# A graph network layer: rows for the first edge pass gathered in the node pass, half of the claims read back in the first edge pass

**Profile.** How to read it: one execution, slowest core, us unless ns; L and a number is a source line. 1 busy time by engine, 2 the same in 40 slices (tenths; PEclk the granted TensorE clock), 3 DMA queues, 4 the chain that set the end, 5 groups by cost and what they waited for, 6 DMA issues and landing times.

```text
span 2296.2 us, 52946 instructions
## 1 busy us (share of the span) xinstructions
PE 1853.5 (81%) x13930; PEld 1462.3 (64%) x13930; DVE 1822.9 (79%) x8033; ACT 1554.5 (68%) x3485; POOL 1186.5 (52%) x1159
## 2 busy tenths in 40 slices
PE   5979999999999988888577777499998888888200
PEld 3657777777777765566366666388776777777200
DVE  6789999999999855554388888499997999899664
ACT  3768888888888744444376666388886888888200
POOL 2126766555555467777667777533330111112476
PEclk9989999999999999999799999799998999999655
DMA  5674444444444345544456666566664887877785
GB/s 165 242 201 168 157 157 166 149 164 166 156 156 166 125 67 81 79 80 80 65 106 119 121 119 119 108 189 193 198 191 133 278 277 277 281 277 280 245 270 172
DMA packets 195484, 387.11 MB, mean 169 GB/s; under 512 B 50096, under 2 KB 88781, under 8 KB 195366
## 3 DMA queue, kind: packets, MB, share of 16 engines
q1 hardware_dynamic: 122678, 310.43, 39.8%
q0 software_dynamic: 59584, 74.91, 17.7%
q10 hardware_dynamic: 13104, 0.61, 0.7%
HBM read 194.86 MB, written 193.49 MB: 169 GB/s over the span
## 4 chain that ended last, share of the span: by engine, by line
PE 40%; DVE 17%; issue 15%; POOL 12%; DMA 7%; ACT 6%; SPq 1%; DVEq 1%; ACTq 0%; POOLq 0%
PE bank L755 11%; POOL big L483 5%; PE bank L915 4%; PE bank L729 4%; POOL x_tab L494 4%; DVE st L1258 4%; PE bank L718 3%; PE bank L775 3%; DMA big<-x_tab,idx 3%; DMA out_dram<-hb,final_idx 3%; PE bank L860 2%; POOL msg_tab L494 2%; ACT hb L1006 2%; PE bank L884 2%; DVE x1b L1336 2%
## 5 line engine op out<-in xcount | busy, mean ns | idle before, releaser
L1258 DVE BATCH_NORM_STATS2 st<-big 128x6 f32<-128x256 f32 x686 | 246.9, 414 | 208.8 <-DMA big<-in_x_dram,idx 124.9
L755 PE MATMUL bank<-w_sb,ht 128*128 128x256 f32 x1568 | 391.4, 392 | 0.0
L755 PEld LDWEIGHTS bank<-w_sb,ht 128*128 128x128 f32 x1568 | 282.2, 190 | 75.2 <-issue 44.6
L483 POOL DMA_INDIRECT big<-x_tab,idx x196 | 193.7, 988 | 182.1 <-ACT h L1006 122.0
L729 PE MATMUL bank<-ident,hb 128*128 128x128 f32 x1568 | 211.4, 278 | 52.3 <-ACT hb L1006 27.9
L960 ACT ACTIVATE sd<-mv,eps_col 128x4 f32<-128x4 f32 (+1 forms) x441 | 128.7, 292 | 183.8 <-DVE mv L1267 181.0
L538 POOL TENSOR_TENSOR big<-big,bias 128x256 f32<-128x256 f32 x98 | 71.8, 733 | 344.0 <-ACT hb L1006 296.5
L462 POOL DMA_INDIRECT node_edge<-node_tab,idx x196 | 188.8, 964 | 86.6 <-issue 52.9
L729 PEld LDWEIGHTS bank<-ident,hb 128*128 128x128 f32 x1568 | 175.5, 142 | 87.2 <-ACT hb L1006 39.8
L915 PE MATMUL bank<-fin_w,ht 128*128 128x128 f32 x1568 | 210.1, 287 | 24.7 <-ACT ht L1142 24.7
L972 ACT ACTIVATE h2b<-x1b,rs 128x256 f32<-128x256 f32 x392 | 214.5, 597 | 12.5 <-DVE rs L1321 1.4
(11 more groups left out here) (242 smaller groups left out, 4705.7 us busy)
## 6 DMA issues: line engine op xcount, KB each, us to landing
big<-in_x_dram SPq DMA_DIRECT2D x97, 512.0 KB, 4.0
x_tab<-x1b SPq DMA_DIRECT2D x97, 512.0 KB
big<-x_tab SPq DMA_DIRECT2D x97, 512.0 KB, 3.6
out_dram<-x1b SPq DMA_DIRECT2D x97, 512.0 KB, 2.9
msg_tab<-zeros SPq DMA_DIRECT2D x50, 256.0 KB, 2.2
tpw_tab<-tpb SPq DMA_DIRECT2D x49, 256.0 KB, 2.0
tpb<-tpw_tab SPq DMA_DIRECT2D x49, 256.0 KB, 2.7
big<-msg_tab SPq DMA_DIRECT2D x49, 256.0 KB, 3.0
```

The source lines that it names most:

```text
L483: pool.indirect_dma_start(xg[:, s.slot(0, 4), i, :], None, table, rows_of(idx3[:, which, t:t + 1])).then_inc(got_sems[s.slot(0, 4)].sem, 16)
L755: last = mm(y, ht[:, q, (2 * j + k) * P:(2 * j + k + 1) * P], w_sb[:, k, :], start=False, stop=(j == 1 and k == 1))
L1258: last = v.bn_stats(st[:, k, j, :], row)
```

**Starting point.**

- time, median of 3 runs: 2296.09 us (2292.86 to 2298.24)
- profiled execution: 2298.25 us, span 2296.2 us
- mean granted TensorE clock: 0.934
- PE busy: 1853.5 us (81%)
- DVE busy: 1822.9 us (79%)
- ACT busy: 1554.5 us (68%)
- POOL busy: 1186.5 us (52%)

**Computes.**

```python
h = jnp.maximum(_layernorm(x), 0.0)
x = x + _L0_gnn_ref(src, dst, h, W, b)
#   deg = 1 + count(col = dst); scaled = (h @ W + b) * rsqrt(deg)
#   out = (segment_sum(scaled[dst], src) + scaled) * rsqrt(deg)
h = jnp.maximum(_layernorm(x), 0.0)
x = x + _L1_gnn_ref(h, [src, dst], edge_attr_4, edge_attr_16, ...)
#   up = h @ W_up (scalar and vector channels); tpw = an MLP of edge_attr_16
#   messages from up[src], tpw and edge_attr_4, summed by dst, a polynomial of them,
#   linear maps, then a normalization over all nodes
```

**Patch.** Each claim step of the node pass gets a fourth indirect DMA, which gathers the rows of `x` at `dst` of its column into `addb` (a ring of four pairs of columns, unused in this pass before). SyncE stores each full pair to a new HBM table by edge, `edge_in`, in its node pass loop (now with a skew of 8). In the first edge pass SyncE loads `xg` from `edge_in`, one DMA a step, where GpSimd had issued two gathers. Of the 98 readings of the claims, 49 stay behind the claim steps and 49 go to the first edge pass, one a step. The pace of GpSimd in the node pass goes from four operations a group to nine for two groups, and VectorE's work on the winners goes behind its first edge pass. `e1_got` and `e2_got` reuse the semaphores of the ring.

```diff
@@
+        edge_in = dram("edge_in", [S, P, 2 * D])
+        def couple(s, d):
+            return s.b * (s.unroll // 2) + (s.u - d) // 2
@@
-        e1_got, e1_out = sems("e1_got", 4), sems("e1_out", 1)
+        row_in, row_out = sems("row_in", 4), sems("row_out", 4)
+        e1_got, e1_out = reused(row_out, S, 4), sems("e1_out", 1)
@@ GpSimd
             def pace(n):
-                if n % 4 == 0 and n // 4 > 3:
-                    pool.wait_ge(p1["x1"].sem, 2 * (n // 4 - 3))
+                if n % 9 == 0 and n > 9:
+                    pool.wait_ge(p1["x1"].sem, 2 * (n // 9 * 2 - 3))
@@ claim_step
-                pace(3 * t)
+                pace(4 * t)
                 landed(pool, claim_out, s, 1)
...
                 for i in range(2):
-                    pace(3 * t + 1 + i)
+                    pace(4 * t + 1 + i)
...
+                pace(4 * t + 3)
+                row = t // 2 % 4
+                if t % 2 == 0 and t >= 8:
+                    pool.wait_ge(row_out[row].sem, 16 * (t // 8))
+                pool.indirect_dma_start(addb[:, row, t % 2, :], None, x, rows_of(idx3[:, 1, t:t + 1])
+                                        ).then_inc(row_in[row].sem, 16)
@@
-            def winner_step(s):
-                t = s.k
-                pace(3 * T + t)
+            def read_winner(t):
                 pool.indirect_dma_start(winner_i[:, t:t + 1], None, claim_tab, rows_of(idx3[:, 1, t:t + 1])
                                         ).then_inc(win_in[0].sem, 16)
             all_landed(pool, claim_out, T)
-            run_written_out(T, 0, winner_step)
+            for t in range(T - S):
+                pace(4 * T + t)
+                read_winner(t)
@@
             def e1_step(s):
-                if s.live():
-                    gather(e1_got, s, 1, x, lambda s: done(pool, e1["relu"], s, 4))
                 if s.k == 4:
                     all_landed(pool, x1_out, G)
                 scatter_add(e1, e1_out, s, 4, x1_tab)
-
-            pool.wait_ge(p1["x1"].sem, 2 * (G - 4))
+                if s.live(4):
+                    read_winner(T - S + s.k - 4)
@@ SyncE, p1_step
+                if s.live(8) and s.k % 2 == 0:
+                    row = s.slot(8, XS) // 2
+                    sp.wait_ge(row_in[row].sem, s.uses(8, XS) * 32)
+                    sp.dma_start(edge_in[couple(s, 8)], addb[:, row].rearrange("p a d -> p (a d)")
+                                 ).then_inc(row_out[row].sem, 16)
+
+            run_groups(sp, 8, p1_step)
+
+            def e1_step(s):
+                if s.live():
+                    if s.k == 0:
+                        all_landed(sp, row_out, S)
+                        sp.wait_ge(p1["x1"].sem, 2 * (G - 4))
+                    done(sp, e1["relu"], s, 4)
+                    sp.dma_start(xg[:, s.slot(0, 4)].rearrange("p a d -> p (a d)"), edge_in[s.at()]
+                                 ).then_inc(e1_got[s.slot(0, 4)].sem, 16)
+
+            run(sp, S, 0, e1_step)
@@ VectorE: the loop of the first edge pass moved ahead of these lines
             dve.wait_ge(win_in[0].sem, 16 * T)
             one = Chain(dve, e3["chain_l"])
             one(v.tensor_copy(winner[:], winner_i[:]))
...
-                    sums = edge_moments(e1, e1_got, s, 2)
+                    sums = edge_moments(e1, e1_got, s, 1)
```

More of the change, by code:

```diff
@@ L109, in all_landed, with reused @@
         eng.wait_ge(one.sem, 16 * dmas * len(range(i, n, len(slots))) + one.base)
-def reused(slots, n, count):
-    return [Signal(one.sem, one.base + 16 * len(range(i, n, len(slots)))) for i, one in enumerate(slots)][:count]
+def reused(slots, n, count, dmas=1):
+    return [Signal(one.sem, one.base + 16 * dmas * len(range(i, n, len(slots)))) for i, one in enumerate(slots)][:count]
 class Chain:
@@ L354, in build @@
                          "merged add")
-        e1_got, e1_out = sems("e1_got", 4), sems("e1_out", 1)
+        row_in, row_out = sems("row_in", 4), sems("row_out", 4)
+        e1_got, e1_out = reused(row_out, S, 4), sems("e1_out", 1)
         e2 = named("e2", "differences chain_m weighted up gram message")
         e2 |= after(e1, "own others eq sidx stats root norm relu turned ht merged add")
-        e2_got, e2_out, tp_in = sems("e2_got", 4), sems("e2_out", 1), sems("tp_in", 2)
+        e2_got, e2_out, tp_in = reused(row_in, S, 4, dmas=2), sems("e2_out", 1), sems("tp_in", 2)
         e3 = named("e3", "chain_p chain_l lead lead_now m_turned mt a_done a b b_turned bt o_done o summed")
@@ L597, in p1_step @@
                     sp.dma_start(rows, x1b[0:n, s.slot(4, 2), :]).then_inc(x1_out[s.slot(4, 2)].sem, 16)
-            run_groups(sp, 4, p1_step)
+                if s.live(8) and s.k % 2 == 0:
[13 more added lines that the diff above has]
+            run(sp, S, 0, e1_step)
             all_landed(sp, tpw_out, S)
@@ L1404, in _ @@
             dve.wait_ge(node_in[0].sem, 16 * 2 * T)
[L1405 to L1414, removed]
             def e1_step(s):
@@ L1438, in _ @@
             run(dve, S, 1, e1_step)
+            dve.wait_ge(win_in[0].sem, 16 * T)
+            one = Chain(dve, e3["chain_l"])
+            one(v.tensor_copy(winner[:], winner_i[:]))
+            from_trash(win_delta, winner, 1)
+            one(v.tensor_tensor(lead_f[:], winner[:], edge_no[:], ALU.is_equal))
+            one(v.tensor_tensor(lead[:], lead_f[:], valid[:], ALU.mult))
+            one(v.scalar_tensor_tensor(out=lead_f[:], in0=dst_f[:], scalar=-float(NOWHERE), in1=lead[:],
+                                       op0=ALU.add, op1=ALU.mult))
+            one(v.tensor_scalar(final_idx[:], lead_f[:], float(NOWHERE), None, ALU.add))
+            v.tensor_scalar(lead_f[:], lead[:], 1.0, None, ALU.mult).then_inc(e3["lead"].sem, 1)
             def e2_step(s):
```

**Estimate beforehand.** The prediction took TensorE to bound the node pass and GpSimd the first edge pass, where scatter pairs also wait for landings. Its terms, +25 - 4 + 1 = +22 us, gave 2318 us, range 2303 to 2329.

**Effect.** Slower: a run takes 1.4% more time than it did.

The changed kernel takes 2328.31 us (median of 6 runs, 2326.41 to 2331.41), the one before 2297.17 us (median of 6, 2292.86 to 2301.06): a ratio of 1.0139 with a 95% interval of 1.0124 to 1.0154, slower by 31 us. The profiled execution took 2328.93 us with a span of 2327.2 us.

The account below looks back on a forecast made before the run.

Parts of the forecast that it names:

- 49 readings in a block ahead of the first scatter: Between node pass and first edge pass: 49 readings at 0.95 + 0.3 us, 61 us, helping make the first scatter 25 us late.
- the ring of four pairs of row buffers: Node pass: SyncE empties pair p only after node group 2p+4, so GpSimd can't begin step 96 before group 92.
- near 838 us: Start of first edge pass: first scatter issued there instead of at 812.89 us, 25 us late and not caught up.
- a store's landing of 4 us: End of node pass: after group 92, done at 760.2 us, the store's landing takes about 4 us.
- two whole claim steps (10 us): After the ring is freed: two claim steps of four GpSimd operations each still follow, 10 us.
- 2 us for the landing of the claims: Before the readings: GpSimd waits 2 us for the claims' landing, estimated from the scatters' wait of 3.06 us.
- a pair would still wait for the landing of the pair before: First edge pass: scatter pairs wait until the pair before has landed, 6.48 us apart even without gathers.
- 4 us given back in the edge pass: First edge pass: 48 intervals at 6.48 instead of 6.56 us a pair give back only about 4 us.
- The strongest way to the other side: First edge pass: scatters land sooner, step about 5.5 us, about 45 us back, 2275 us; faster by over 0.2% 0.08.
- Two small terms: Extra DMA in the node pass and index work between the edge passes: may add 1 us together.

**Why the change made the kernel 31 us slower, and where the prediction stood.**

**The outcome.** The prediction said slower, by 22 us, to 2318 us. The kernel became slower by 31 us, to 2328.31 us. Two causes make it up. One delays the start of the first edge pass, the other lengthens its steps; the pass runs at the pace of its 49 pairs of accumulating scatters. The times are those of one profiled execution of each kernel:

| | before | after | difference |
|---|---|---|---|
| first scatter of the pass | 812.89 us | 836.98 us | +24.1 us |
| 48 intervals between pairs | 314.70 us | 325.48 us | +10.8 us |
| from the last pair to the end of the span | 1168.6 us | 1164.7 us | -3.9 us |
| span | 2296.2 us | 2327.2 us | +31.0 us |

**Main cause: 49 readings in a block ahead of the first scatter.** The forecast was that the ring of four pairs of row buffers would tie GpSimd's claim steps to the node groups, that 49 readings would stand behind them in one block, and that the first scatter would start near 838 us. The mechanism was right, and the scatter started at 836.98, 0.3 us behind the last reading. Two runs show the cause. With all readings moved into the edge pass the first scatter came at 814.34 us and the kernel took 2307.69 us, 1.0072 times the kernel before instead of 1.0139. With the ring emptied two node groups earlier and the same pace, the block and the first scatter both moved forward by 16.5 us (12.7 of them are the two groups, the rest is mostly a node pass that ended 3 us earlier), and the ratio fell to 1.0084. What was left without the block, 1.0072, is for the most part the second cause: the first scatter was back at 1.5 us behind the kernel before, but the 48 intervals still took 10.5 us more. The delay is not made up later, as the pass has a nearly fixed time per pair.

**That the time came out at 837 was partly luck.** Between node group 92, whose end frees the ring, and the first scatter, the forecast had a store's landing of 4 us, two whole claim steps (10 us), 2 us for the landing of the claims, and 61 us of readings. Measured, group 92 ended at 763.2 us, 3 us later than in the kernel before, and the gather of rows that waited for the ring started 5.3 us after that. But only this gather waits for the ring: the three operations ahead of it in its step had run from 760.89 us on, before the ring was free. So 6.4 us of claim work were left, not 10, and no wait for the claims was left at all (the first reading followed the last gather after 0.3 us). The errors of +3.0 and +1.3 us and +1.2 us in the readings cancelled those of -3.6 and -2. In the other four changed kernels the node pass ended at 791.0 to 792.5 us; with the row load issued twice, which keeps the block as it was, it ended at 791.6 us and the first scatter came at 832.82. So about 4 of the 24.1 us may belong to the node pass and the store of this one execution; no other execution of the changed kernel was traced.

**Removing both row gathers from the step gave nothing.** The forecast was that a pair would still wait for the landing of the pair before, 6.48 us as at the pass's end, and that little would come back. That the landing would bind was right. It did so by a little already in the kernel before: most first scatters of a pair started 0.38 to 0.57 us after the row gathers there, where the gap between two operations that wait for nothing is 0.30 us. GpSimd's own work in a step fell from four operations, 6.4 us with their gaps, to three, about 5.1 us, and the difference turned into waiting for the landing of the second scatter.

**The step that failed: 4 us given back in the edge pass.** This is the second cause. The prediction took 6.48 us a step from the pass's end in the kernel before, where nothing else was in flight, and forecast a gain of 4 us over 48 intervals. The term measured a loss of 10.8 us: 6.78 us a step. The change also put a plain load of 256 KB into each step, and it goes out as the second scatter of a pair does (one load was issued at 1028.83 us, the scatter at 1028.93). The prediction took the landing as unchanged by it, without a reason. The landing that the chain waits for, worked out from the step less 1.88 us between the two scatters and 0.77 us from landing to the next, is:

| plain loads of 256 KB beside the pair | step | landing of the second scatter |
|---|---|---|
| none (last seven intervals after the change) | 6.48 us | 3.83 us |
| one (first 40 intervals after the change) | 6.77 us | 4.12 us |
| two (the row load issued twice) | 7.62 us | 4.97 us |
| three (one step, at 1108 us) | 9.18 us | 6.53 us |

The trace's own landings in this chain agree: 4.03 and 4.21 us with one load, 5.13 and 4.94 with two, 6.51 with three, and 3.69 to 3.88 with none. The step with three loads is a single one in each kernel; in two others it took 8.41 and 8.68 us.

It was not the readings: with none of them in the pass the step was 6.78 us, and with two of them a step 6.78 us as well. One load a step costs about 0.2 us against the 6.57 us of the kernel before over the same 40 intervals, 8.3 us in all, the one step with three loads costs another 2.7 us, and the last seven intervals give 0.2 us back; the sum is the 10.8 us. With one load the effect is small: with the ring emptied earlier the same 40 intervals took 6.72 us. What carries the cause is the row load issued twice (one run), which took the step to 7.62 us. The gathers that the load replaced moved as many bytes, but GpSimd issued them behind the scatters of the pair, on the queue of the scatters itself, and the scatters landed in 3.8 us. Whether the later issue, the shared queue or the rows' place in HBM made them harmless was not tried; that the plain load does harm is shown by the doubled load.

The Trainium skill, "DMA: Bandwidth & Descriptors", section "Queues, rings and completion order", says that each DMA engine takes packets from the queues that have work in turn. By that rule a load on SyncE's queue would get its share of each engine between the packets of a scatter. The trace agrees so far as the landing grows, from 3.83 to 4.12, 4.97 and 6.53 us with none to three loads; that turn-taking is the reason is argued, not shown.

**The strongest way to the other side did not come about.** The prediction named a step of TensorE's 5.5 us, if the scatters landed sooner without row gathers in their queue. They landed no sooner: 3.9 us at the median over both scatters of a pair, against 3.8 before.

**Two small terms.** The forecast had 1 us for extra DMA in the node pass and for the index work between the edge passes together. The node pass took the extra DMA, 196 GB/s in the place of 159. It ended 3 us later in the profiled execution of the change, but between 791.0 and 792.5 us with the same stores in the four other kernels (791.7 before), so a lasting cost is not shown. The work on the winners' indices between the passes cost nothing: from the first gather of the second edge pass to its first scatter there were 24.3 us before and 24.2 after. The 3.9 us given back behind the first edge pass were not followed further; over the six kernels this stretch took 1164.0 to 1168.6 us.

**What to carry to other kernels.**

When work is taken out of a step, look for the wait that stands right behind it: if a chain of "issue, landing, next issue" is nearly as long as the issuing engine's own work, the removal buys nothing, and the end of a loop, where only the chain is left, shows its length. That length holds only for the traffic that was there when it was read; here a plain load beside the critical scatter lengthened its landing, where gathers issued behind it had not. So when a transfer moves to another queue, ask what it now runs beside. And a ring of buffers between two engines bounds how far one may run ahead, whatever a looser pace in the code allows: count where the last of the work lands before asking what the moved work costs, and which operation of a step waits for the ring, as those ahead of it don't.

**What the runs showed of the hardware.**

- The landing of a scatter with accumulation (2 x 128 rows of 1 KB in flight) grows with plain loads on another queue, and not in proportion to their number: 3.83 us without, 4.12, 4.97 and 6.53 us with one, two and three loads of 256 KB. One nearly hides, the second and third cost 0.9 and 1.6 us (the third in a single step).
- Gathers of one 4-byte element for each of 128 partitions cost GpSimd as much as gathers of 1 KB rows, 0.95 to 0.99 us on average, and added nothing to the landing of the scatters ahead of them in the same queue (a step of 6.78 us with none and with two).
